# Graph attention over sorted edges: two small operands moved into PSUM, the one-hot made in f32, and the segment sum moved ahead of the q gather

## The diff under test

- The node numbers 0, 2, 4, ... that the one-hot is compared with lie in PSUM (bank 6) in f32, no longer in SBUF in bf16.
- The one-hot is made in f32 by VectorE, two quads ahead, no longer three. The copy that widened it on ScalarE, and its buffer, are gone. The transposes are in f32.
- ScalarE computes the exponentials twice: into the columns that the segment sum adds up, and into PSUM (bank 7), from where VectorE takes them for the weighting.
- The segment sum has two PSUM banks, no longer four. It goes in two halves, each of which waits for the additions of the same half of the quad before. On TensorE it now stands between the transposes and the q gather; before, it stood behind both.

```diff
-        onehot = sb("onehot", [P, 4, G * P], bf16)
-        onehot32 = sb("onehot32", [P, 2, G * P], f32)
+        onehot = sb("onehot", [P, 4, G * P], f32)
...
-        def seg(j, t):
-            return bank(4 + 2 * (j % 2) + t // 2)[:, (t % 2) * WD:(t % 2 + 1) * WD]
+        SEG_BANK, IOTA_BANK, EXP_BANK = 4, 6, 7
+        iota_p = bank(IOTA_BANK)[:, 0:P]
+        exp_p = bank(EXP_BANK)[:, 0:G * H]
+
+        def seg(t):
+            return bank(SEG_BANK + t // 2)[:, (t % 2) * WD:(t % 2 + 1) * WD]
...
-            def expand(q, j, first2):
-
-                act.wait_ge(oh_ready, q + 1)
-                if not first2:
-                    act.wait_ge(seg_ready, q - 1)
-                act.activation(onehot32[:, j % 2, :], onehot[:, j % 4, :], ACT.Copy).then_inc(oh32_ready, 1)
-
             def exps(q, j, first2):
                 act.wait_ge(att_done, q + 1)
                 if not first2:
-                    act.wait_ge(seg_ready, q - 1)
+                    act.wait_ge(seg_ready, 2 * (q - 1))
                 a = att[:, j % 2, :].rearrange("p (g h) -> p g h", g=G)
                 act.activation(wgt[:, j % 2, :, D:WD], a, ACT.Exp).then_inc(exp_ready, 1)
+
+            def exps_to_psum(q, j, first):
+                if not first:
+                    act.wait_ge(w_done, q)
+                act.activation(exp_p, att[:, j % 2, :], ACT.Exp).then_inc(exp_ready, 1)
...
                 for j in range(4):
                     s = i * 4 + j
+                    if has(s):
+                        exps_to_psum(s, j, first and j == 0)
                     if has(s + 4):
                         copy_ring(s + 4, j, i * (16 * G) + 16 * G)
-                    if has(s):
-                        expand(s, j, first and j < 2)
+                    if has(s + 2):
+                        move_T(s + 2, j + 2, False)
                     if has(s + 1):
                         exps(s + 1, j + 1, first and j == 0)
-                    if has(s + 3):
-                        move_T(s + 3, j + 3, False)
...
-                    ins = pe.transpose(bank(j % 2)[:, t * P // 2:(t + 1) * P // 2].bitcast(bf16),
-                                       onehot[:, j % 4, t * P:(t + 1) * P], ident16[:, :])
+                    ins = pe.transpose(bank(j % 2)[:, t * P:(t + 1) * P], onehot[:, j % 4, t * P:(t + 1) * P], ident[:, :])
...
-            def segment_sum(q, j, first2):
+            def segment_sum(q, j, first):
                 pe.wait_ge(w_done, q + 1)
-                pe.wait_ge(oh32_ready, q + 1)
-                if not first2:
-                    pe.wait_ge(acc_done, (q - 1) * G)
-                for t in range(G):
-                    ins = pe.matmul(seg(j, t), onehot32[:, j % 2, t * P:(t + 1) * P], wgt[:, j % 2, t, :], start=True, stop=True)
-                ins.then_inc(seg_ready, 1)
+                for half in range(2):
+                    if not first:
+                        pe.wait_ge(acc_done, (q - 1) * G + 2 * half + 2)
+                    for t in (2 * half, 2 * half + 1):
+                        ins = pe.matmul(seg(t), onehot[:, j % 4, t * P:(t + 1) * P], wgt[:, j % 2, t, :], start=True, stop=True)
+                    ins.then_inc(seg_ready, 1)
...
                     if has(s + 2):
+                        transposes(s + 2, j + 2, False)
+                    if has(s - 1) and not (first and j == 0):
+                        segment_sum(s - 1, j + 3, first and j == 1)
+                    if has(s + 2):
                         gather_q(s + 2, j + 2, later[j], False)
-                    if has(s + 3):
-                        transposes(s + 3, j + 3, False)
-                    if has(s - 1) and not (first and j == 0):
-                        segment_sum(s - 1, j + 3, first and j <= 2)
...
             def onehots(q, j, first):
                 dve.wait_ge(ring_ready, q + 1)
                 if not first:
-                    dve.wait_ge(t_ready, q - 3)
-                    dve.wait_ge(oh32_ready, q - 3)
+                    dve.wait_ge(seg_ready, 2 * (q - 3))
                 oh = onehot[:, j % 4, :].rearrange("p (g n) -> p g n", g=G)
-                dve.tensor_tensor(oh, iota16[:, :].unsqueeze(1).to_broadcast([P, G, P]),
+                dve.tensor_tensor(oh, iota_p.unsqueeze(1).to_broadcast([P, G, P]),
                                   ring[:, j % 4, R_LOC, :].unsqueeze(2).to_broadcast([P, G, P]), ALU.is_equal
                                   ).then_inc(oh_ready, 1)
...
             def weight(q, j):
-                dve.wait_ge(exp_ready, q + 1)
+                dve.wait_ge(exp_ready, 2 * q + 2)
                 w = wgt[:, j % 2, :, 0:D].rearrange("p g (h e) -> p g h e", h=H)
                 v = kv[:, j % 4, :, D:KV].rearrange("p g (h e) -> p g h e", h=H)
-                e = wgt[:, j % 2, :, D:WD].unsqueeze(3).to_broadcast([P, G, H, HD])
+                e = exp_p.rearrange("p (g h) -> p g h", g=G).unsqueeze(3).to_broadcast([P, G, H, HD])
                 dve.tensor_tensor(w, v, e, ALU.mult).then_inc(w_done, 1)
...
             def accumulate(q, j, t, at, first):
-                if t == 0:
-                    dve.wait_ge(seg_ready, q + 1)
+                if t % 2 == 0:
+                    dve.wait_ge(seg_ready, 2 * q + t // 2 + 1)
...
-                dve.tensor_tensor(a, a, seg(j, t), ALU.add).then_inc(acc_done, 1)
+                dve.tensor_tensor(a, a, seg(t), ALU.add).then_inc(acc_done, 1)
...
-                    if has(s + 3):
-                        onehots(s + 3, j + 3, first and j == 0)
+                    if has(s + 2):
+                        onehots(s + 2, j + 2, first and j < 2)
```

More of the change, by code:

```diff
@@ L87, in build @@
         ident = sb("ident", [P, P], f32)
-        ident16 = sb("ident16", [P, P], bf16)
-        iota16 = sb("iota16", [P, P], bf16)
+        iota32 = sb("iota32", [P, P], f32)
         ones = sb("ones", [P, P], f32)
@@ L106, in build @@
         kv_out_buf = wgt[:, :, :, :].rearrange("p a b c -> p (a b c)")[:, 0:2 * KV].rearrange("p (s c) -> p s c", s=2)
-        cnt = onehot32[:, 1, 0:NB + 1]
-        thr = onehot32[:, 1, P:P + NB + 1]
+        cnt = onehot[:, 1, 0:NB + 1]
+        thr = onehot[:, 1, P:P + NB + 1]
         cnt_i = prod[:, P:2 * P].bitcast(i32)
@@ L112, in build @@
             keys[:, SIDE - QUADS:SIDE].bitcast(i32),
-            onehot32[:, :, :].rearrange("p a b -> p (a b)").bitcast(i32),
+            onehot[:, 2:4, :].rearrange("p a b -> p (a b)").bitcast(i32),
             wgt[:, :, :, :].rearrange("p a b c -> p (a b c)").bitcast(i32))]
@@ L140, in build @@
         acc_zero = sem("acc_zero")
-        ring_ready, oh_ready, t_ready, ohT_ready, oh32_ready = (sem(n) for n in ("ring_ready", "onehot_ready", "transposed", "onehotT_ready", "onehot32_ready"))
+        ring_ready, oh_ready, t_ready, ohT_ready = (sem(n) for n in ("ring_ready", "onehot_ready", "transposed", "onehotT_ready"))
         q_ready, seg_ready, exp_ready = sem("q_gathered"), sem("seg_summed"), sem("exp_ready")
@@ L347, in _ @@
                                     pattern=[[-1, P]], channel_multiplier=1))
-            link(pool.tensor_copy(ident16[:, :], ident[:, :]))
             link(pool.iota(cnt_i[:, 0:P], [[2, P]], base=0, channel_multiplier=0))
-            link(pool.tensor_copy(iota16[:, :], cnt_i[:, 0:P]))
+            link(pool.tensor_copy(iota32[:, :], cnt_i[:, 0:P]))
             link(pool.iota(cnt_i[:, 0:NB + 1], [[-P, NB + 1]], base=0, channel_multiplier=0))
@@ L506, in move_T @@
                     act.wait_ge(q_ready, q - 1)
-                act.activation(onehotT[:, j % 2, :], bank(j % 2)[:, 0:CH // 2].bitcast(bf16), ACT.Copy).then_inc(ohT_ready, 1)
+                act.activation(onehotT[:, j % 2, :], bank(j % 2), ACT.Copy).then_inc(ohT_ready, 1)
             for q in range(4):
@@ L511, in _ @@
             act.wait_ge(decoded, 2)
-            for q in range(3):
-                move_T(q, q, q < 2)
+            for q in range(2):
+                move_T(q, q, True)
             exps(0, 0, True)
@@ L644, in gather_q @@
                 ins.then_inc(q_ready, 1)
-            def segment_sum(q, j, first2):
+            def segment_sum(q, j, first):
                 pe.wait_ge(w_done, q + 1)
-                pe.wait_ge(oh32_ready, q + 1)
-                if not first2:
-                    pe.wait_ge(acc_done, (q - 1) * G)
-                for t in range(G):
-                    ins = pe.matmul(seg(j, t), onehot32[:, j % 2, t * P:(t + 1) * P], wgt[:, j % 2, t, :], start=True, stop=True)
-                ins.then_inc(seg_ready, 1)
-            for q in range(3):
-                transposes(q, q, q < 2)
+                for half in range(2):
[4 more added lines that the diff above has]
+                    ins.then_inc(seg_ready, 1)
+            for q in range(2):
+                transposes(q, q, True)
             pe.wait_ge(decoded, 3)
@@ L876, in accumulate @@
                 a = acc[:, bass.ds(at[t], WD)]
-                dve.tensor_tensor(a, a, seg(j, t), ALU.add).then_inc(acc_done, 1)
```

(6 more changed lines are left out.)

## What the kernel has to compute

```python
rowEmbeds, colEmbeds = embeds[src], embeds[dst]        # 400000 x 128
q = (rowEmbeds @ qTrans).reshape(e, 8, 16)
k = (colEmbeds @ kTrans).reshape(e, 8, 16)
v = (colEmbeds @ vTrans).reshape(e, 8, 16)
expAtt = jnp.exp(jnp.clip(jnp.einsum('ehd,ehd->eh', q, k), -10.0, 10.0))
attNorm = segment_sum(expAtt, src, n)[src]
att = expAtt / (attNorm + 1e-08)
res = segment_sum((att[:, :, None] * v).reshape(e, 128), src, n) + embeds
out = layernorm_scaled(res)
x = layernorm(x + out)
```

## Baseline

| What | Before |
|---|---|
| Time, median of 3 runs (lowest to highest) | 5182.48 us (5180.15 to 5185.19) |
| Span of the profiled execution | 5176.7 us |
| GpSimd busy | 3381.6 us (65%) |
| VectorE busy | 3795.6 us (73%) |
| TensorE matmul busy | 2983.2 us (58%) |
| ScalarE busy | 1637.7 us (32%) |
| GpSimd, indirect DMAs (L387) | 3224, 3270.6 us, mean 1014 ns |
| VectorE, one-hots (L844) and weighting (L869) | 806 each, mean 684 and 692 ns |
| ScalarE, widening (L494) | 806, mean 622 ns |
| TensorE, transposes in bf16 (L631) | 3224, mean 277 ns |

### Profiler output for the unedited kernel

One profiled execution on the slowest core, in us unless ns is written; L12 is line 12 of the kernel. 1 busy time (PEld: TensorE's weight loads), 2 busy tenths in 40 slices (PEclk: granted clock), 3 DMA queues, 4 the chain that ended last, 5 costly groups with the idle time before them and its releaser, 6 DMA issues.

```text
span 5176.7 us, 88866 instructions
## 1 busy us (share of the span) xinstructions
PE 2983.2 (58%) x17001; PEld 2661.1 (51%) x17002; DVE 3795.6 (73%) x8860; ACT 1637.7 (32%) x4136; POOL 3381.6 (65%) x3288
## 2 busy tenths in 40 slices
PE   0212546666666666666666666666666666666640
PEld 0212335555556655556555555555556565555540
DVE  9999986666666666666666666666666666666668
ACT  7785432222222222222222222222222222222225
POOL 0000027777777777777777777777777777777755
PEclk9556877777777777777777777777777777777755
DMA  0000223333333333333333333333333333333363
GB/s 34 0 0 22 85 68 100 100 99 99 100 99 99 99 100 98 99 99 100 99 100 99 99 99 99 100 99 101 100 101 99 99 99 98 99 100 99 99 68 85
DMA packets 208263, 458.72 MB, mean 89 GB/s; under 512 B 53994, under 2 KB 104678, under 8 KB 208102
## 3 DMA queue, kind: packets, MB, share of 16 engines
q0 software_dynamic: 154752, 422.78, 29.3%
q1 hardware_dynamic: 53478, 35.58, 2.3%
HBM read 438.90 MB, written 19.25 MB: 89 GB/s over the span
## 4 chain that ended last, share of the span: by engine, by line
POOL 24%; issue 24%; DVE 23%; DMA 23%; PE 3%; DVEq 2%; ACT 1%; POOLq 1%; SPq 0%; ACTq 0%
POOL kv L387 24%; DMA kv<-kv_rows,ring 22%; DVE keys L720 5%; DVE keys L721 4%; DVE acc L877 4%; DVE wgt L869 2%; PE psum L642 1%; DVE att L862 1%; DVE att L857 1%; PE psum L652 1%; DVE keys L966 1%; DVE keys L736 1%; DVE keys L737 1%; DVE keys L953 1%; PE psum L586 1%
## 5 line engine op out<-in xcount | busy, mean ns | idle before, releaser
L387 POOL DMA_INDIRECT kv<-kv_rows,ring x3224 | 3270.6, 1014 | 1250.3 <-issue 923.1
L642 PE MATMUL psum<-q_nodes,onehotT 128*128 x6448 | 1276.4, 359 | 1494.9 <-ACT onehotT L507 1490.6
L642 PEld LDWEIGHTS psum<-q_nodes,onehotT 128*128 128x128 f32 x6448 | 1079.1, 253 | 1685.1 <-issue 1685.1
L853 DVE TENSOR_TENSOR prod<-kv,psum 128x512 f32<-128x512 f32 x806 | 553.9, 687 | 1188.1 <-DMA kv<-kv_rows,ring 1131.7
L652 PE MATMUL psum<-wgt,onehot 128*128 128x136 f32 x6448 | 1328.8, 369 | 8.1 <-DVE wgt L869 8.1
L652 PEld LDWEIGHTS psum<-wgt,onehot 128*128 128x128 f32 x6448 | 1197.3, 269 | 9.0 <-DVE wgt L869 9.0
L501 ACT ACTIVATE wgt<-att 128x32 f32<-128x32 f32 x806 | 184.7, 229 | 3169.2 <-DVE att L862 2510.8
L877 DVE TENSOR_TENSOR acc<-acc,psum 128x136 f32 x3224 | 939.8, 291 | 124.7 <-PE psum L652 0.7
L869 DVE TENSOR_TENSOR wgt<-kv,wgt 128x512 f32<-128x512 f32 x806 | 557.5, 692 | 38.4 <-issue 35.1
L844 DVE TENSOR_TENSOR onehot<-iota,ring 128x512 bf16<-128x512 bf16 x806 | 550.8, 684 | 0.0
L857 DVE TENSOR_REDUCE att<-prod 128x32 f32<-128x512 f32 x806 | 546.9, 679 | 0.1
(11 more groups left out here) (101 smaller groups left out, 1015.7 us busy)
## 6 DMA issues: line engine op xcount, KB each, us to landing
kv<-kv_rows,ring POOLq DMA_INDIRECT x3224
kv_rows<-wgt SPq DMA_DIRECT2D x98, 128.0 KB, 1.7
kv<-in_x SPq DMA_DIRECT2D x26, 448.0 KB, 4.2
out<-keys SPq DMA_DIRECT2D x13, 448.0 KB, 3.3
acc<-in_src SPq DMA_DIRECT2D x1, 1562.5 KB, 6.9
acc<-in_dst SPq DMA_DIRECT2D x1, 781.5 KB, 9.9
acc<-in_dst SPq DMA_DIRECT2D x1, 781.0 KB, 8.4
kv<-in_x SPq DMA_DIRECT2D x2, 384.0 KB, 3.7
```

Of the source, the lines that this page charges most:

```text
L387: pool.indirect_dma_start(kv[:, j, t, :], None, kv_dram, bass.IndirectOffsetOnAxis(ap=ring[:, j, R_IDX, t:t + 1], axis=0)).then_inc(gather ...
L642: ins = pe.matmul(bank(2 + j % 2)[:, t * D:(t + 1) * D], onehotT[:, j % 2, t * P:(t + 1) * P], q_nodes[:, bass.ds(at[t], D)], start=True, ...
L853: dve.tensor_tensor(p, kv[:, j % 4, :, 0:D], ps, ALU.mult).then_inc(chain_v, 1)
```

## Timing with the edit

The kernel now needs 3.1% more time.

| | Before | After |
|---|---|---|
| Time, median of 4 runs (lowest to highest) | 5183.83 us (5180.15 to 5189.82) | 5340.55 us (5335.5 to 5359.73) |
| Ratio, 95% interval | 1 | 1.0306 (1.0286 to 1.0325) |
| Span of the profiled execution | 5176.7 us | 5357.8 us |
| GpSimd, mean of one gather | 1014 ns | 947 ns |
| TensorE granted clock, mean over the run | 0.749 | 0.768 |

A forecast was written before the change was run, and what follows sets the result against it. GpSimd's gathers were taken to bound the edge loop: undisturbed gathers save 226 us, putting the floor at 4956 us; with 30 us allowed for the second cycle, the forecast was 4985 us, range 4940 to 5140.

The forecast's parts named there:

- gathers under two VectorE operations lose time: Edge loop: gathers beginning under a VectorE operation with two SBUF operands (one-hot, weighting) are slowed, 1.35 us under the one-hot.
- a PSUM operand ends it: Edge loop: with a PSUM operand in one-hot and weighting, all gathers should take 0.95 us, saving 226 us.
- the gathers, at 5.0 us per quad, would set the pace: Edge loop: undisturbed GpSimd gathers follow every 1.25 us, 5.0 us per quad instead of 5.29, floor 4956 us.
- The ring: Edge loop: product, additions, half a segment sum, q gather, hand-offs; about 4.6 us at faster matmuls, 30 us allowed.
- TensorE would mostly run fast, because its pauses shrink: TensorE in the edge loop: idle gaps should shrink; the slow gather followed an idle 2.91 us, the fast one 0.95.
- The way to the other side: Edge loop: TensorE runs as in the 2.01 us gather, cycle 5.9 us, kernel about 5650 us; slower had chance 0.13.
- the widening, the second exponential and the f32 transposes are off the path: ScalarE's removed widening, the added exponential and the f32 transposes were claimed to lie off the gathers' path; no size given.

## Review

### Why the prediction was wrong

The main cause of the loss is that the segment sum lost half of its PSUM banks, so that it waits for the additions of the quad before, while the q gather stands behind it on TensorE. Product, additions, segment sum, q gather and the next product became a ring of 4.9 us per quad with fast matmuls and up to 5.9 with slow matmuls, 5.52 on average, where the gathers need 5.0. With the banks alone given back the kernel took 4970.16 us, 4.0% less than before; with the halved banks and the new order of sum and q gather alone put into the kernel before, it took 5499.34 us, 6.2% more.

- **That gathers under two VectorE operations lose time, and that a PSUM operand ends it: right.** The mean gather fell from 1014 to 947 ns, as predicted. Of the gathers that began under the one-hot or the weighting between 1000 and 4800 us, 556 of 774 took over 1.0 us before, and none of 578 after. (The mean alone would not show this: with the sum held in the kernel before it fell to 958 ns in the loop, with both operands in SBUF, because only 104 gathers began under the two.) Where GpSimd sets the pace, the change is worth 205 us (5175.53 to 4970.16 us, banks given back); 226 were forecast. The Trainium skill states this contention in "GPSIMD Engine Reference", section 1, "Specifications": GpSimd shares its SBUF interfaces with VectorE, in contention with VectorE instructions that have two SBUF inputs. The trace agrees: 1.35 us for a gather under such a one-hot before, 0.95 us for one under the weighting now.
- **That the gathers, at 5.0 us per quad, would set the pace: wrong.** The 5.0 itself holds: with the banks given back the gathers stood 1.256 us apart. The ring was seen, too, but put at 4.6 us, under the gathers' 5.0. This is the step that failed, in three terms: two here, and the clock below. First, at the fast clock the ring is 4.91 us: from the product to the last addition 2.54 us (2.55 forecast), then the sum's second half 0.73 (0.6 forecast), q gather 1.15, and hand-offs of 0.49 (0.3), of which 0.33 stand between the sum and the q gather, where TensorE's program computes its addresses. Second, once per turn of four quads VectorE loads block numbers and computes addresses inside the ring, and that quad takes 5.54 us; the prediction had no such term. Three quads of 4.91 and one of 5.54 make 5.07 us.
- **That TensorE would mostly run fast, because its pauses shrink: wrong, and the largest term.** The longest pauses did shrink, from 3.9 us ahead of the q gather to 1.4 ahead of the sum (both between 1000 and 4800 us), but the mean granted clock of the loop stayed at 0.77, against 0.76 before: a mixture of its two levels, 1.2 and 2.4 GHz. Quads with slow matmuls take some 5.7 to 5.9 us, and six in ten are slow. The loop's mean of 5.52 us lies 0.45 above the 5.07 of fast quads, 360 us in 806 quads. With the transposes done twice the clock was 0.94, and the kernel took 5055.58 us. Before the change the slow quads were there too, but hidden behind the gathers.
- **The way to the other side was named and priced** at 5.9 us per quad for slow matmuls throughout. The slow quads measured 5.7 to 5.9, but they are six in ten and not all. The clock of 0.76 that the kernel before already showed lies about halfway between its levels. Halfway between the forecast's own 4.6 and 5.9 lies 5.25, above the gathers' 5.0 and hardly under the 5.29 of the kernel before; with the measured 4.9 it is 5.4. That was the term to compare, and not the ring's faster end.
- **That the widening, the second exponential and the f32 transposes are off the path: right, as far as was tried.** Doing the transposes twice made the changed kernel faster; they fill a wait. The other two were not tried alone; ScalarE has 1% of the chain that ended last, before and after.

That the held sum alone costs 6.2% and the whole change only 3.1% lies in the share of fast quads. Slow quads take about the same in both (5.5 to 5.8 us with the sum held alone), but with the sum held alone every q gather of 650 quads took over 1.7 us, while 257 of 668 took under 1.25 in the changed kernel. Left open: what keeps TensorE slow there. The f32 transposes fill more of its wait than the bf16 ones did (clock 0.768 against 0.675), but the changed kernel with the q gather ahead of the sum has them too and a clock of 0.659. Not run: the kernel before with halved banks and its old order.

### What to carry to other kernels

When a change takes a second buffer away, follow the new wait around its whole ring (who frees the buffer, what stands behind the wait in the same engine's program, what that releases) and compare the ring with the present pace at the clock that the profile shows, not at the best one. Here PSUM was given more cheaply by letting the node numbers and the exponentials share a bank, under an order that keeps engines apart (4970.16 us), than by taking the second buffer of a ring (5340.55 us). And an engine that, like TensorE before the change, is 58% busy and makes up 3% of the chain that ended last can still have no room, because its slack is what hides its slow clock.

### What the runs showed of the hardware

Work that no one needs made the kernel 5% faster. Four more transposes per quad, done in TensorE's wait, took the granted clock in the middle of the loop from 0.77 to 0.94, and the time from 5340.55 to 5055.58 us. Before the sum's first half the wait was 0.98 us with them, and 1.42 without, in the fast quads read. The reading that fits both is that the pauses which the ring leaves in TensorE's work keep the clock down, and that slow matmuls in turn lengthen the ring; which pauses count was not tried. In the kernel before with the sum held, where transposes are in bf16 and short, the clock was down to 0.675, and with the q gather put ahead of the sum in the changed kernel to 0.659.

A gather was long only where it began under a VectorE operation with two SBUF operands. Between 1000 and 4800 us of the kernel before no other gather took over 1.0 us, and at the median one that began under the one-hot or the weighting ended 0.82 us after that operation.
